# Logits from the unscaled transposed residual, a doubled residual turned in one pass, and new orders, in a one-core vision tower

### What is the reference?

```python
h = gelu(unfold(x) @ weight + bias)                     # 64 images x 6 tokens x 64 channels
h = h + attention(layernorm(h))                         # ends in a layernorm of its own
x2 = layernorm(h)
logits = x2 @ gate_w + gate_b                           # 16 experts
top_probs, top_idx = top_k(softmax(logits), 2)          # normalised to sum 1
dispatch = sum(one_hot(top_idx) * top_probs[..., None])
hidden = silu(x2 @ w1[e]) * (x2 @ w2[e])                # every expert e
out = h + sum_e dispatch[e] * (hidden[e] @ w3[e])
```

### Which lines change?

Seven parts. (1) The logits are computed from `uT`, the transposed residual ahead of its scaling; VectorE multiplies them by the reciprocal deviation and adds the bias, which is loaded on 96 rows, into `lgt`. Chunk 0's logits lie in a bank of `ps_c`, so the second gate matmul group waits for their reading. (2) The residual is written twice side by side (`u2`), and one transpose a tile turns both copies. (3) Warm matmuls: nine at the start instead of eight, two instead of three behind the second image tile, one new behind the second convolution, and two instead of eleven between the first scores and the first expert matmul. (4) VectorE adds the first convolution's bias before the fourth packing copy, and copies the folded maps ahead of the first statistics. (5) The third image tile's transfer is issued behind the arrival of the maps instead of the first image tile. (6) ScalarE copies V ahead of a table load, and the two tanh steps go earlier. (7) New orders on VectorE and TensorE from the second residual to the third spread.

```diff
-            sp.wait_ge(s_img[0], 16)
+            sp.wait_ge(s_maps, 16)
             tile_in(2)
...
+            copy_V(0)
             nc.scalar.preload_act_table_set("natural_log_exp_and_others")
-            copy_V(0)
             softmax(0)
             sums_of(0)
+            copy_V(1)
             rstd_out(0)
-            copy_V(1)
...
             nc.scalar.preload_act_table(ACT.Silu)
+            tanh(0)
             silu(0)
             copy_uT(1)
-            tanh(0)
             silu(1)
             silu(2)
             high_part(0)
+            tanh(1)
             silu(3)
             silu(4)
             silu(5)
-            tanh(1)
...
-                    ins = nc.vector.scalar_tensor_tensor(u[:, g, :], ps_o[c][0:TOK, k * OUTW + C:k * OUTW + 2 * C],
-                                                         rstd[:, 1, g:g + 1], h0c[:, g, :], ALU.mult, ALU.add)
+                    ins = nc.vector.scalar_tensor_tensor(u2[:, g, :, :], twice(ps_o[c][0:TOK, k * OUTW + C:k * OUTW + 2 * C]),
+                                                         rstd[:, 1, g:g + 1], twice(h0c[:, g, :]), ALU.mult, ALU.add)
...
-                lg = ps_o[c][0:TOK, 0:CHUNK * EXPERTS].rearrange("p (t e) -> p t e", t=CHUNK)
-                link(*[nc.vector.max(top8[:, g, :], lg[:, g - c * CHUNK, :]) for g in tiles])
+                if c:
+                    dve.wait_ge(rstd_ready, POWERS.index((2, c)) + 1)
+                    dve.wait_ge(R_psum, c + 1)
+                else:
+                    dve.wait_ge(ln_rstd_ready, LN_LATE.index((2, c)) + 1)
+                for g in tiles:
+                    k = (g - c * CHUNK) * EXPERTS
+                    nc.vector.scalar_tensor_tensor(lgt[:, g, :], lg_bank(c)[0:TOK, k:k + EXPERTS], rstd[:, 2, g:g + 1],
+                                                   gate_b, ALU.mult, ALU.add).then_inc(lg_ready, 1)
+                dve.wait_ge(lg_ready, CHUNK * (c + 1))
+                link(*[nc.vector.max(top8[:, g, :], lgt[:, g, :]) for g in tiles])
...
             pack_low(2)
+            centre_b2()
+            add_bias(0)
             pack_low(3)
-            add_bias(0)
-            centre_b2()
+            copy_maps()
             stats_in(0)
-            copy_maps()
+            centre_h0(0)
             scale_in(0)
-            centre_h0(0)
...
             scale_x(0)
+            best_two(0)
             residual(1)
             stats_x(1)
-            best_two(0)
             places(0)
             dispatch(0)
             scale_x(1)
+            best_two(1)
             low_part(0)
-            best_two(1)
+            places(1)
             weigh(0)
-            places(1)
+            dispatch(1)
             weigh(1)
-            dispatch(1)
...
-                    for h in range(2):
-                        last = mm(ps_o[c][h * C:(h + 1) * C, UT_COL + t * TOK:UT_COL + (t + 1) * TOK],
-                                  u[:, c * CHUNK + t, :], ident[0:TOK, 0:TOK], start=True, stop=True)
+                    last = nc.tensor.transpose(ps_o[c][:, UT_COL + t * TOK:UT_COL + (t + 1) * TOK],
+                                               u2[:, c * CHUNK + t, :, :].rearrange("p a d -> p (a d)"), ident[0:TOK, 0:TOK])
...
-                pe.wait_ge(xT_ready, c + 1)
-                gate_b2 = gate_row.rearrange("p (a e) -> p a e", a=1).to_broadcast([1, CHUNK, EXPERTS])
-                mm(ps_o[c][0:TOK, 0:CHUNK * EXPERTS].rearrange("p (t e) -> p t e", t=CHUNK), ones_row[:], gate_b2,
-                   start=True, stop=False, skip_group_check=True)
+                pe.wait_ge(uT_ready, c + 1)
                 for t in range(CHUNK):
...
-                    last = mm(ps_o[c][0:TOK, t * EXPERTS:(t + 1) * EXPERTS], xT[0:C, cols], gate_w[0:C, :],
-                              start=False, stop=(t == CHUNK - 1), skip_group_check=True)
+                    last = mm(lg_bank(c)[0:TOK, t * EXPERTS:(t + 1) * EXPERTS], uT[0:C, cols], gate_w[0:C, :],
+                              start=True, stop=True)
...
             conv(1, range(HSTEP // 2, HSTEP))
+            keep_clock(1, ps_b[1])
             y_to_T(0)
...
-            keep_clock(1, ps_d)
+            mask(1)
             subtract_max(0)
-            mask(1)
-            keep_clock(1, ps_d)
             y_to_T(1)
-            keep_clock(1, ps_d)
+            keep_clock(1, ps_b[1])
             attend(0)
-            keep_clock(1, ps_d)
             project(1)
             values(1)
             scores(1)
             transposed_scores(1)
+            subtract_max(1)
+            u_to_T(0)
             keep_clock(1, ps_a[0])
-            subtract_max(1)
-            keep_clock(1, ps_a[0])
-            u_to_T(0)
-            keep_clock(1, ps_d)
             attend(1)
-            keep_clock(1, ps_a[0])
+            logits(0)
             rstd_rows(0)
-            keep_clock(3, ps_a[0])
             pe.wait_ge(s_w[0], 16)
             up(0, 0)
-            logits(0)
+            up(0, 1)
             u_to_T(1)
-            up(0, 1)
             up(0, 2)
+            logits(1)
             rstd_rows(1)
+            dispatch_to_T(0)
             up(0, 3)
-            dispatch_to_T(0)
-            logits(1)
             up(0, 4)
...
             up(1, 0)
+            dispatch_to_T(1)
+            spread(2)
             up(0, 7)
-            spread(2)
-            dispatch_to_T(1)
```

More of the change, by code:

```diff
@@ L34 @@
 FFN_COLS = 2 * GROUP * HIDDEN + GROUP * C
-WARM = 8
+WARM = 9
 BLOCKS = SEQ + 1
@@ L53 @@
                          ("tokb", 128, 1), ("scale", TOK, 1), ("ln2_b", TOK, C), ("rel", TOK, SEQ),
-                         ("gate_w", 128, EXPERTS), ("gate_b", 1, EXPERTS)):
+                         ("gate_w", 128, EXPERTS), ("gate_b", TOK, EXPERTS)):
     if _name == "tokb":
@@ L103, in vit_tower @@
         relmask = sb("relmask", [TOK, TOK])
-        ones_row = sb("ones_row", [1, TOK])
         iota16 = sb("iota16", [TOK, EXPERTS])
@@ L114, in vit_tower @@
         PT = sb("PT", [TOK, TILES, TOK])
-        u = sb("u", [TOK, TILES, C])
+        u2 = sb("u2", [TOK, TILES, 2, C])
         uT = sb("uT", [128, ALL])
@@ L127, in vit_tower @@
         shift = sb("shift", [TOK, TILES])
+        lgt = sb("lgt", [TOK, TILES, EXPERTS])
         top8 = sb("top8", [TOK, TILES, 8])
@@ L150, in part @@
             return small[0:rows, c0:c0 + n]
-        tokb, lnb, g1col, qkvR, projR, g2row, b2row, scale_c, rel_rows, gate_w, gate_row = (
+        tokb, lnb, g1col, qkvR, projR, g2row, b2row, scale_c, rel_rows, gate_w, gate_b = (
             part(n) for n in ("tokb", "ln1_b", "ln1_g", "qkv", "proj", "ln2_g", "ln2_b", "scale", "rel",
@@ L180, in chunk_cols, with twice, lg_bank @@
             return slice(c * CTOK, (c + 1) * CTOK)
+        def twice(rows):
+            return rows.rearrange("p (a d) -> p a d", a=1).to_broadcast([TOK, 2, C])
+        def lg_bank(c):
+            return ps_o[c] if c else ps_c[0]
         def up_weights(i, h, p):
@@ L215, in vit_tower @@
         R_psum, xT_ready, h1_ready = sem("R_psum"), sem("xT_ready"), sem("h1_ready")
-        logit_done, gap_ready, tanh_done = sem("logit_done"), sem("gap_ready"), sem("tanh_done")
+        logit_done, lg_ready, gap_ready, tanh_done = sem("logit_done"), sem("lg_ready"), sem("gap_ready"), sem("tanh_done")
         idx_done, wtop_done = sem("idx_done"), sem("wtop_done")
@@ L272, in _ @@
                                     pattern=[[-1, 128]], channel_multiplier=1).then_inc(ident_ready, 1)
-            nc.gpsimd.memset(ones_row[:], 1.0).then_inc(ones_ready, 1)
             nc.gpsimd.memset(eps_col[:], EPS).then_inc(ones_ready, 1)
@@ L312, in whole_residual @@
                 for g in range(t0, t0 + CHUNK):
-                    nc.gpsimd.tensor_scalar(h1[:, g, :], u[:, g, :], shift[:, g:g + 1], b2m[:, 0:1],
+                    nc.gpsimd.tensor_scalar(h1[:, g, :], u2[:, g, 0, :], shift[:, g:g + 1], b2m[:, 0:1],
                                             ALU.add, ALU.add).then_inc(h1_ready, 1)
@@ L382, in rstd_x @@
                 act.wait_ge(var3_ready, CHUNK * (c + 1))
-                act.wait_ge(ones_ready, 3)
+                act.wait_ge(ones_ready, 2)
                 rstd_of(2, c, mv[:, 2, c * CHUNK:(c + 1) * CHUNK, 1], eps_col[0:TOK, :])
@@ L588, in stats_x @@
             def stats_x(c):
-                link(*statistics([u[:, c * CHUNK + k, :] for k in range(CHUNK)], 2, c))
+                link(*statistics([u2[:, c * CHUNK + k, 0, :] for k in range(CHUNK)], 2, c))
                 if c:
@@ L615, in places @@
                 t = slice(c * CHUNK, (c + 1) * CHUNK)
-                lg = ps_o[c][0:TOK, 0:CHUNK * EXPERTS].rearrange("p (t e) -> p t e", t=CHUNK)
                 for g in tiles:
-                    nc.vector.max_index(idx8[:, g, :], top8[:, g, :], lg[:, g - c * CHUNK, :]).then_inc(idx_done, 1)
+                    nc.vector.max_index(idx8[:, g, :], top8[:, g, :], lgt[:, g, :]).then_inc(idx_done, 1)
                 dve.wait_ge(idx_done, CHUNK * (c + 1))
@@ L827, in attend @@
```

(7 more changed lines are left out.)

### What did one profiled run look like?

The page is one execution under the profiler, slowest core; times in us unless marked ns, Lnnn a source line. Parts: engine busy times, 40 slices in busy tenths (PEclk is TensorE's granted clock), DMA queues, the critical chain, the costliest instruction groups (busy, mean ns, idle before and its releaser), DMA issues.

```text
span 50.8 us, 1118 instructions
## 1 busy us (share of the span) xinstructions
PE 46.0 (91%) x402; PEld 33.4 (66%) x402; DVE 31.6 (62%) x117; ACT 20.1 (40%) x43; POOL 10.5 (21%) x30
## 2 busy tenths in 40 slices
PE   0999989579989999999999999999999999999910
PEld 0334176268469788775688879988776767679700
DVE  2506984658547655548596218898977866995120
ACT  0903914830219804366768657975300002000200
POOL 3982001803200500292348500000000000000000
PEclk9999999999999999999999999999999999999999
DMA  0599994079999600000000000000000000000011
GB/s 0 36 335 393 302 306 180 0 168 400 432 419 390 268 0 0 0 6 0 0 0 0 13 0 0 0 0 0 0 0 0 0 0 0 13 0 0 0 37 40
DMA packets 1794, 4.75 MB, mean 94 GB/s; under 512 B 701, under 2 KB 766, under 8 KB 1534
## 3 DMA queue, kind: packets, MB, share of 16 engines
q1 hardware_dynamic: 1712, 4.61, 24.9%
q10 hardware_dynamic: 78, 0.08, 1.5%
HBM read 4.59 MB, written 0.10 MB: 92 GB/s over the span
## 4 chain that ended last, share of the span: by engine, by line
PE 74%; DMA 15%; DVE 2%; issue 2%; SPq 2%
DMA img<-in_img 15%; PE ps_d L893 12%; PE ps_a L884 9%; PE ps_c L884 7%; PE ps_b L884 6%; PE ps_p L921 4%; PE ps_a L756 4%; PE ps_a L727 3%; PE ps_d L727 2%; PE ps_c L800 2%; PE ps_a L793 2%; PE ps_c L767 2%; PE ps_b L788 2%; PE ps_b L820 1%; PE ps_b L812 1%
## 5 line engine op out<-in xcount | busy, mean ns | idle before, releaser
L727 PE MATMUL ps_d<-warm 128*128 128x512 bf16 x18 | 6.5, 468 | 1.2 <-DVE warm L469 1.2
L893 PE MATMUL ps_d<-hid,w 128*64 128x192 f32 x64 | 6.5, 336 | 0.0
L641 DVE TENSOR_TENSOR xd<-ps_p,xT 128x384 f32<-128x384 f32 x8 | 4.4, 556 | 1.8 <-PE ps_p L921 1.5
L893 PEld LDWEIGHTS ps_d<-hid,w 128*64 128x64 f32 x64 | 4.1, 136 | 1.7 <-issue 1.3
L409 ACT COPY ysum<-ps_d 128x192 f32<-128x192 f32 x2 | 0.6, 318 | 11.2 <-PE ps_d L893 11.2
L331 ACT COPY packed<-img 128x336 f32<-128x336 f32 x4 | 3.3, 836 | 4.0 <-DMA img<-in_img 4.0
L756 PE MATMUL ps_a<-packed,tokw 128*64 128x192 f32 x48 | 4.3, 331 | 0.2 <-DMA tokw<-in_tokw 0.2
L300 POOL TENSOR_TENSOR rstd<-ve,half_neg 96x2 f32<-96x2 f32 x4 | 2.8, 700 | 8.1 <-DVE ve L532 5.6
L727 PEld LDWEIGHTS ps_d<-warm 128*128 128x128 bf16 x18 | 1.8, 115 | 3.7 <-issue 1.7
L756 PEld LDWEIGHTS ps_a<-packed,tokw 128*64 128x64 f32 x48 | 3.3, 137 | 1.1 <-DMA tokw<-in_tokw 0.7
L921 PE MATMUL ps_p<-dT,both 40*128 40x384 f32 x8 | 3.6, 454 | 0.0
(11 more groups left out here) (160 smaller groups left out, 90.2 us busy)
## 6 DMA issues: line engine op xcount, KB each, us to landing
w<-in_ffn SPq DMA_DIRECT2D x2, 1024.0 KB, 6.1
img<-in_img SPq DMA_DIRECT2D x4, 344.0 KB, 3.9
w<-in_ffn SPq DMA_DIRECT2D x1, 512.0 KB, 7.9
tokw<-in_tokw SPq DMA_DIRECT2D x1, 416.0 KB, 4.8
out_dram<-res SPq DMA_DIRECT2D x2, 48.0 KB, 1.6
small<-in_small ACTq DMA_DIRECT2D x1, 81.8 KB
small<-in_small SPq DMA_DIRECT2D x1, 52.0 KB, 3.5
```

What stands on the lines that cost most here:

```text
L641: nc.vector.tensor_tensor(xd[:, k, :].rearrange("p (q n) -> p q n", q=2), ps_p[:, 0:2 * CTOK].rearrange("p (q n) -> p q n", q=2), two, ALU ...
L727: mm(free_bank[:, first:first + columns], warm[:, 0:128], warm[:, 0:columns], start=True, stop=True)
L893: last = mm(ps_y[h * C:(h + 1) * C, chunk_cols(c)], w3_of(h * PAIRS + p), hid[:, p, h, chunk_cols(c)], start=(p == 0), stop=(p == PAIRS - 1))
```

### What were the times without the change?

| what | before |
|---|---|
| median of 3 runs | 52.92 us (52.61 to 54.59) |
| the profiled execution | 52.57 us |
| its span, first to last instruction | 50.8 us |
| TensorE matmuls busy | 46.0 us, 91% of the span |
| VectorE busy | 31.6 us, 62% |
| ScalarE busy | 20.1 us, 40% |
| mean granted TensorE clock | 1.000 |
| warm matmuls (L727) | 18 recorded, 6.5 us busy |

### Did it help?

The kernel now needs 3.9% less time.

The changed kernel takes 50.75 us (median of ten runs, 50.37 to 51.45) against 52.82 us before (ten runs, 52.42 to 54.59): ratio 0.961, 95% interval 0.9569 to 0.9651, so 2.07 us or 3.9% faster. Repeated on two other occasions it gave 0.9593 (0.9553 to 0.9633) and 0.9613 (0.9523 to 0.9703). The ratios compare the faster executions of each kernel, and six of the twelve of the changed one that were taken with the result took 51.16 to 51.45 us and are left out of its ratio.

The account below looks back on a forecast made before the run. The prediction took TensorE's instructions to set the end from about 13 us; -3.0 removed, +0.2 added warm matmul, +1.0 new waits and -0.4 at the front sum to -2.2 us, giving 50.7 us, range 49.8 to 52.0.

Parts of the forecast that it names:

- From about 13 us TensorE works almost without a gap, so its instructions set the end: From about 13 us to the output: work taken from TensorE counts where no other engine then makes it wait.
- The warm matmuls: Between first softmax and first expert matmul: nine of eleven removed, about 2.0 us less; new TensorE waits put at 1.0 us.
- Bias matmuls and turning the residual in one pass: Both chunks: bias matmuls ahead of the logits gone, 0.55 us less; residual turned in one pass, about 0.45 us less.
- The spread should not stall TensorE: At the dispatch's spread: logits ahead of the scaling let the dispatch start some 2 us sooner, so no TensorE stall.
- The front: Bias addition freed from the fourth packing copy: second convolution about 0.4 us earlier; one added warm matmul behind it costs 0.22 us.
- The strongest way to the other side: Gaps near 23 us lower the clock for some 6 us of matmuls: about 3 us more, 53.9 us; slower by over 2%: 0.07.

### Why was the prediction right?

The main cause: from the first expert matmul to the output TensorE sets the end of this kernel, and the change lets it start that part sooner and gives it less to do there. In the trace of the changed kernel that began like that of before, the lead is 0.78 us at the second convolution, grows by 0.30 us up to the first expert matmul and by 1.47 us up to the first spread (that stretch takes 5.44 instead of 6.91 us), and 0.40 us are lost behind it: 2.15 us at the end, against 2.07 us by the medians.

Single parts, undone or alone, agree. With the front undone (image transfer, bias addition and the order ahead of the first scores) the changed kernel lost 0.56 us. With nine warm matmuls (on zeros, their result read by nobody) alone taken out, the kernel before gained 0.56 us, and putting them back cost the changed kernel 0.62 us. With neither of these two, only the part behind the first scores changed, the kernel gained 0.60 us by its ratio and 0.91 us in its trace. Together that is 1.7 to 2.1 us; each of the figures from ratios is known to some 0.3 or 0.4 us only, so the shares are rough.

- "From about 13 us TensorE works almost without a gap, so its instructions set the end": right for the kernel before, and for the changed one from the first expert matmul (23.25 us) on. There four warm matmuls, 0.87 us, put in between the first expert matmuls and the first spread, lengthened that stretch by 1.45 us, and nothing of it was made up by the end. Ahead of it the chain of waits of the changed kernel runs through VectorE and ScalarE, and work taken from TensorE counted only in part.
- The warm matmuls, 2.0 us removed with 1.0 us of new waits for the whole change: the mechanism was right, the wait too small. Nine of them out alone gave 0.56 us, so about 1.4 us of the 2.0 had only filled waits for residual, statistics and `xT`.
- Bias matmuls and turning the residual in one pass, 1.0 us: mis-sized the other way. The stretch to the first spread shrank by 1.47 us: 0.56 for the two bias matmuls, 0.17 for the one turning that lies there (0.31 against 0.48), 0.44 for the first chunk's logits, which now run in the wait for `xT` ahead of the stretch (not in the sum at all), and 0.30 us for what now stands behind another neighbour: the second chunk's logits (0.26 against 0.35), the transposed dispatch (0.33 against 0.43) and the five groups of expert gate matmuls (3.92 against 4.03). The second group, for one, takes 0.65 us behind the first, where it took 0.85 behind the turning matmuls.
- "The spread should not stall TensorE": wrong by 0.2 us for the first spread, which waits for the dispatch and takes 0.39 us in the chain of waits instead of 0.18. The third takes 0.37 instead of 0.18 us with no wait that the trace shows: it comes right behind the transposed dispatch and no longer behind an expert group. From the first spread to the first down matmul the changed kernel needs 5.63 us, before 5.23.
- The front, 0.4 us gained less 0.2 us for the added warm matmul: too small for the executions in which the first convolution starts early: undoing it cost 0.56 us against four executions of 50.40 to 50.67 us. The step that failed was to price the order on VectorE only. The image transfers also move (the fourth tile is used from 8.66 instead of 9.36 us), and the bias addition now starts as soon as the first convolution ends. So the gain hangs on when that convolution starts, which the sum doesn't have. With a start at 6.40, 7.09 and 7.32 us in the three profiled executions of the changed kernel the second convolution led by 0.78, 0.16 and -0.07 us. In the kernel before it came at 11.02 us with a start at 6.50 us, and at 11.08 us with one at 7.31 us in the trace without the nine warm matmuls.
- The strongest way to the other side, a fall of the granted clock (its 53.9 us is 0.2 us above its own 50.7 + 3): it did not come in the changed kernel, whose mean clock was 0.996 to 1.000 in all its executions, but it is real here. With nine warm matmuls out and the front of before, one of four executions had a mean clock of 0.967, in the kernel before and in the changed one alike, and took 53.62 and 53.00 us, 1.4 and 1.9 us above the medians. With spare matmuls of 16 and 32 columns put in behind the first expert matmuls, three of eleven executions fell to a mean clock of 0.905 or 0.906 and took some 4 us longer than the others; in the profiled one the clock was 0.50 for some 10 us.

So the mechanism was right and the closeness of 50.7 us is in part luck, since errors cancel: the warm matmuls gave some 0.4 us less than the sum had and the front about as much more, and what the stretch to the first spread gave beyond the sum was lost again behind that spread.

A rule bears on what a group costs behind another. The Trainium skill, page "TensorE: Matmul & The Clock Gate", Part 3, "The mechanism", says that weight loads overlap matmuls in flight only when their row groups differ. The trace agrees for expert groups, which alternate between the two halves of the rows (0.65 us behind one another, 0.85 us behind the 128-row warm matmuls); it does not for an expert group behind a spread, which shares rows 0 to 39 with its first half and still takes 0.65 us. That uncovered weight loads are the whole of the difference was not tried.

### What carries over to other kernels?

Price a filler matmul by the wait that stands behind it: take the fillers out of the kernel before alone, and the gain is what they held, here 0.56 of 2.0 us. Where one engine works without a gap, add up its pieces in the chain of waits and count for each moved call what stands before and behind it, since a neighbour of another kind cost 0.2 us per group here. Move a small matmul into a wait that you can't remove, as the first chunk's logits were. And when a step is freed from one wait, look at what it waits for next: the bias addition now waits for a convolution whose start varies by 0.9 us from one execution to another.

### What did the runs show of the hardware?

The clock fell with TensorE at work. With 0.28 us of one-row and 0.44 us of 16-column matmuls added behind the first expert group (and 0.28 us more further on), the granted clock went from 1.00 to 0.50 at about 24.9 us in the profiled execution, and TensorE had been busy without a gap since the first expert group began at 23.17 us. The wait of 0.54 us for `xT` just ahead of that is not enough by itself: the changed kernel has it too and kept 0.996 or more in all its executions. Whether the small matmuls would do it without that wait was not tried. Four warm matmuls of 512 columns about the same places left the mean clock at 0.993 or more in all eight executions. The Trainium skill, page "Trainium Architecture — The Big Picture", section "What this means for kernel authors", says that TensorE runs at 1.2 or 2.4 GHz depending on recent activity; the windows of that run show both levels, 0.50 and 1.00. With nine warm matmuls out and the front of before, one of four executions each, of the kernel before and of the changed one, had a mean clock of 0.967 and took 53.62 and 53.00 us. The changed kernel, which has the nine out too but one warm matmul more behind the second convolution and another front, kept its clock in all its executions; that the one matmul is what keeps it was not tried.

At the start the traces do not tell the whole: in the first profile of the changed kernel the three maps' matmuls are busy 0.91 us and the first convolution began at 7.32 us, in the second 0.56 us and 6.40 us, and the granted clock is given as 1.00 in both; what differs there stays open, though it moves the time of the changed kernel by up to 0.85 us (last instruction at 47.21 against 46.37 us).
